# Cross-attention's projections on two groups of 64 rows instead of the whole array

**Trace summary.** How to read it: one execution, slowest core, us unless ns; L and a number is a source line. 1 busy time by engine, 2 the same in 40 slices (tenths; PEclk the granted TensorE clock), 3 DMA queues, 4 the chain that set the end, 5 groups by cost and what they waited for, 6 DMA issues and landing times. The chain is left out here.

```text
span 2602.5 us, 69702 instructions
## 1 busy us (share of the span) xinstructions
PE 2523.7 (97%) x25942; PEld 1799.7 (69%) x25942; DVE 2095.8 (81%) x7982; ACT 2111.1 (81%) x3232; POOL 128.9 (5%) x274
## 2 busy tenths in 40 slices
PE   6999999999999999999999999999999999988987
PEld 3777777777777777777777777777677776766654
DVE  6888888888888888888888888888888888744776
ACT  5888888888888888888888888888888888857872
POOL 0000000000000000000000000000000000020000
PEclk9999999999999999999999999999999999988898
DMA  2000000020000000020000000010000000110000
GB/s 97 10 10 11 11 11 11 6 66 19 11 11 11 11 9 11 11 76 8 8 11 9 11 11 11 26 58 11 11 11 7 9 11 8 38 39 1 1 7 10
DMA packets 56560, 47.40 MB, mean 18 GB/s; under 512 B 32992, under 2 KB 51456, under 8 KB 56192
## 3 DMA queue, kind: packets, MB, share of 16 engines
q1 hardware_dynamic: 56320, 45.10, 5.8%
HBM read 41.57 MB, written 3.51 MB: 17 GB/s over the span
## 5 line engine op out<-in xcount | busy, mean ns | idle before, releaser
L506 DVE MAX8 cand<-scores 128x8 f32<-128x128 f32 x4096 | 829.6, 277 | 239.4 <-issue 239.4
L550 DVE SCALAR_TENSOR_TENSOR probs<-scores,top,probs 128x1024 f32<-128x1024 f32 x512 | 648.1, 1294 | 74.9 <-POOLq L382 73.0
L704 ACT ACTIVATE probs<-scores,neg_max 128x1024 f32<-128x1024 f32 x512 | 589.7, 1163 | 1.8 <-DVE neg_max L526 1.8
L673 ACT ACTIVATE scores<-ring 128x1024 f32<-128x1024 f32 x512 | 503.6, 1024 | 8.3
L847 PE MATMUL ring<-keys,q_x 64*128 64x512 f32 x2048 | 508.2, 615 | 0.0
L870 PE MATMUL o_acc<-pt,values 128*64 128x128 f32 x8192 | 505.3, 276 | 0.0
L673 ACT ACTIVATE pt<-ring 128x1024 f32<-128x1024 f32 x512 | 499.5, 1041 | 2.8 <-PE ring L862 2.8
L814 PE MATMUL ring<-wv_x,ctx_sb 128*128 128x128 f32 x4096 | 493.1, 279 | 0.1
L814 PEld LDWEIGHTS ring<-wv_x,ctx_sb 128*128 128x128 f32 x4096 | 469.0, 192 | 27.8 <-issue 26.6
L806 PE MATMUL ring<-ctx_sb,wk_x 128*128 128x512 f32 x1024 | 468.8, 601 | 7.7 <-issue 7.7
L870 PEld LDWEIGHTS o_acc<-pt,values 128*64 128x64 f32 x8192 | 443.6, 137 | 17.2
(11 more groups left out here) (194 smaller groups left out, 1549.8 us busy)
## 6 DMA issues: line engine op xcount, KB each, us to landing
ctx_sb<-ctx_t SPq DMA_DIRECT2D x16, 1024.0 KB, 5.2
wq_x<-w_pack SPq DMA_DIRECT2D x32, 128.0 KB, 2.3
wk_x<-w_pack SPq DMA_DIRECT2D x32, 128.0 KB, 2.2
wv_x<-w_pack SPq DMA_DIRECT2D x32, 128.0 KB, 2.1
wo_x<-w_out SPq DMA_DIRECT2D x32, 128.0 KB, 2.0
w_rounded<-xq_first SPq DMA_DIRECT2D x30, 80.0 KB, 1.6
weights<-w_rounded SPq DMA_DIRECT2D x1, 2240.0 KB, 8.6
x_sb<-x SPq DMA_DIRECT2D x1, 1024.0 KB, 5.6
```

The costliest lines, as they stand in the source:

```text
L506: last = dve.max(cand[:, h, head, 8 * k:8 * k + 8], scores[:, h, head, k * GRP:(k + 1) * GRP])
L550: dve.scalar_tensor_tensor(out=probs[:, head, chunk], in0=scores[:, par, head, chunk], scalar=top[:, par, head, TOPK - 1:TOPK], in1=probs[ ...
L673: return act.activation(dst, src, ACT.Copy)
L704: act.activation(probs[:, head, chunk], scores[:, par, head, chunk], ACT.Exp, bias=neg_max[:, par, head:head + 1], scale=float(D) ** -0.5, ...
```

**Starting point.**

| | us |
|---|---|
| median of 3 runs | 2603.53 |
| the profiled execution | 2604.29 |
| its span | 2602.5 |
| TensorE busy (PE) | 2523.7 (97%) |
| weight loads (PEld, beside PE) | 1799.7 (69%) |
| VectorE busy (DVE) | 2095.8 (81%) |
| ScalarE busy (ACT) | 2111.1 (81%) |
| DMA, mean | 18 GB/s |
| L847 scores, 64x512, x2048 | 508.2 |
| L870 probabilities times values, x8192 | 505.3 |
| L814 V projection, 128x128, x4096 | 493.1 |
| L806 K projection, 128x512, x1024 | 468.8 |
| L797 Q projection, 128x256, x128 | 37.1 (32.8 + 4.3) |
| L885 flag sum, 128x64, x128 | 17.6 |

**Task.**

```python
# x: (4, 256, 256), ctx: (4, 4096, 256), 16 heads of 64 channels, float32
q = (layernorm(x) @ Wq).reshape(b, t, H, D).transpose(0, 2, 1, 3) * inv_temp
k = (ctx @ Wk).reshape(b, s, H, D).transpose(0, 2, 1, 3)
v = (ctx @ Wv).reshape(b, s, H, D).transpose(0, 2, 1, 3)
scores = einsum('bhtd,bhsd->bhts', q, k) / sqrt(D)      # masked, where the mask is false
p = softmax(scores) where scores >= the 32nd largest of the row, else 0
p = p / (sum(p) + 1e-8)
x = x + einsum('bhts,bhsd->bhtd', p, v) reshaped to (b, t, 1024) @ Wo
```

**Change tried.** Each projection is computed on two groups of 64 rows at a time: the lower group takes the first 512 of 1024 keys, the upper one the other 512, and each passes through all 256 channels in four steps of 64. Context, weights and normalised rows are laid out for that (four quarters of 64 channels, present in both groups of partitions for the weights), with more and smaller transfers; the rows of the batch at work are copied by DMA into the first 128 columns of xnT. The flag sum and Q are computed on two groups as well, and ScalarE reads them from two places. The spare buffer of the top-k fallback is halved (SLOW).

```diff
-SLOW = 2048
+SLOW = 1024
...
-    xnT = sb("xnT", [P, 2, B * T])
-    wq_sb = sb("wq_x", [P, 2, P])
-    wk_sb = sb("wk_x", [P, 2, P])
+    xnT = sb("xnT", [P, 4, B * P])
+    wq_sb = sb("wq_x", [P, 4, P])
+    wk_sb = sb("wk_x", [P, 4, P])
...
+    def group(half):
+
+        return slice(half * D, (half + 1) * D)
...
+        def quarters(dst, half, i):
+
+            return dst[group(half), 2 * i:2 * i + 2, :].rearrange("r c n -> r (c n)")
+
         def load_weights(p):
-            sp.dma_start(wq_sb[:].rearrange("p c (h d) -> p c h d", h=2),
-                         w_pack[p, :, 0:WK].rearrange("p (c h u d) -> p c h u d", c=2, h=2, u=2)[:, :, :, 0, :])\
-                .then_inc(weights_in, 16)
-            sp.dma_start(wk_sb[:].rearrange("p c n -> p (c n)"), w_pack[p, :, WK:WT]).then_inc(weights_in, 16)
+            for half in range(2):
+                for i in range(2):
+                    sp.dma_start(quarters(wk_sb, half, i), w_pack[p, group(i), WK:WT]).then_inc(weights_in, 16)
+            for half in range(2):
+                for i in range(2):
+                    sp.dma_start(quarters(wq_sb, half, i).rearrange("r (c d) -> r c d", d=D),
+                                 w_pack[p, group(i), 0:WK].rearrange("r (c u d) -> r c u d", u=2, d=D)[:, :, 0, :])                        .then_inc(weights_in, 16)
...
         def load_ctx(b, n):
-            sp.dma_start(ctx_sb[:, :, n * WIDE_CH:(n + 1) * WIDE_CH],
-                         ctx_t[b, :, :, n * WIDE_CH:(n + 1) * WIDE_CH].rearrange("c p s -> p c s"))\
-                .then_inc(ctx_in[n], 16)
+            for half in range(2):
+                key = n * WIDE_CH + half * CH
+                for i in range(2):
+                    sp.dma_start(ctx_sb[group(half), 2 * i:2 * i + 2, n * CH:(n + 1) * CH],
+                                 ctx_t[b, :, group(i), key:key + CH].rearrange("c r s -> r c s")).then_inc(ctx_in[n], 16)
...
+            if g % NB == NB - 2 and g + 2 < PAIRS:
+
+                sp.wait_ge(ring_full, at(g, ("X", 1, 0)) + 1)
+                row = (g // NB + 1) * P
+                sp.dma_start(xnT[:, :, 0:P], xnT[:, :, row:row + P]).then_inc(rows_in, 16)
...
-                ins = act.activation(flags[:], src[0:1, 768:768 + 2 * NG], ACT.Copy, accum_out=flag_sum[:])
+                ins = act.activation(flags[:], src[0:1, :].rearrange("p (a n) -> p a n", a=2)[:, :, DM + P:DM + P + 2 * NG],
+                                     ACT.Copy, accum_out=flag_sum[:])
...
-        def project_q(g, dst):
-            row = (g // NB) * T
-            for c in range(2):
-                last = pe.matmul(dst, wq_sb[:, c, :],
-                                 xnT[:, c, row:row + T] if isinstance(g, int) else xnT[:, c, bass.ds(row, T)],
-                                 start=(c == 0), stop=(c == 1))
+        def project_q(g, slot, at):
+
+            pe.wait_ge(rows_in, (g // NB) * 16 + 16)
+            for j in range(4):
+                for half in range(2):
+                    last = pe.matmul(ring[slot][:, half * CH + at:half * CH + at + P], wq_sb[group(half), j, :],
+                                     xnT[group(half), j, 0:P], start=(j == 0), stop=(j == 3))
             return last
 
         def project_k(n, slot):
-            for u in range(WIDE_CH // 512):
-                for c in range(2):
-                    key = n * WIDE_CH + u * 512
-                    last = pe.matmul(ring[slot][:, u * 512:(u + 1) * 512], wk_sb[:, c, :], ctx_sb[:, c, key:key + 512],
-                                     start=(c == 0), stop=(c == 1))
+            for j in range(4):
+                for half in range(2):
+                    last = pe.matmul(ring[slot][:, half * CH:(half + 1) * CH], wk_sb[group(half), j, :],
+                                     ctx_sb[group(half), j, n * CH:(n + 1) * CH], start=(j == 0), stop=(j == 3))
             return last
 
         def project_v(n, slot):
-            for i in range(WIDE_CH // P):
-                for c in range(2):
-                    key = n * WIDE_CH + i * P
-                    last = pe.matmul(ring[slot][:, i * P:(i + 1) * P], ctx_sb[:, c, key:key + P], wv_sb[:, c, :],
-                                     start=(c == 0), stop=(c == 1))
+            for i in range(CH // P):
+                for j in range(4):
+                    for half in range(2):
+                        key, dst = n * CH + i * P, half * CH + i * P
+                        last = pe.matmul(ring[slot][:, dst:dst + P], ctx_sb[group(half), j, key:key + P],
+                                         wv_sb[group(half), j, :], start=(j == 0), stop=(j == 3))
             return last
...
-                ins = pe.matmul(ring[slot][0:1, 768:768 + 2 * NG], ones[:], over[:].rearrange("p a n -> p (a n)"),
-                                start=True, stop=True)
+                for half in range(2):
+                    at = half * CH + DM + P
+                    ins = pe.matmul(ring[slot][:, at:at + 2 * NG], ones[group(half), :].broadcast_to((D, P)),
+                                    over[group(half)].rearrange("p a n -> p (a n)"), start=True, stop=True)
             if h and (not isinstance(g, int) or g + 1 < PAIRS):
-                pe.wait_ge(weights_in, 48 * (g + 2))
-                ins = project_q(g + 1, ring[slot][:, 256:256 + T])
+                pe.wait_ge(weights_in, 16 * 9 * (g + 2))
+                ins = project_q(g + 1, slot, DM)
```

More of the change, by code:

```diff
@@ L147, in build @@
         shared = {name: ctx.enter_context(nc.sbuf_tensor(name, shape, F32)) for name, shape in (
-            ("x_sb", [P, B * TT, DM]), ("ident", [P, P]), ("ctx_sb", [P, 2, S]), ("encoding", [P, TT, DM]),
+            ("x_sb", [P, B * TT, DM]), ("ident", [P, P]), ("ctx_sb", [P, 4, S // 2]), ("encoding", [P, TT, DM]),
             ("xq_first", [P, TT, DM]), ("cols", [P, 2, 4]), ("rby_sb", [P, 3]), ("logit_scale", [P, 1]),
@@ L152, in build @@
         room = shared["ctx_sb"]
-        late = {name: room[:, c, at:at + n].rearrange("p (c n) -> p c n", c=k) for name, c, at, n, k in (
-            ("wq_sb", 0, 0, 1024, 2), ("wk_sb", 1, 0, 1024, 2), ("wv_sb", 0, 1024, 512, 2), ("wo2_sb", 0, 1536, 512, 2),
-            ("rows", 1, 1024, 1024, 4))}
+        late = {"wq_sb": room[:, 0:2, 0:512], "wk_sb": room[:, 2:4, 0:512],
+                "wv_sb": room[:, 0, 512:1024].rearrange("p (c n) -> p c n", c=2),
+                "wo2_sb": room[:, 1, 512:1024].rearrange("p (c n) -> p c n", c=2),
+                "rows": room[:, 2:4, 512:1024].rearrange("p a (b n) -> p a b n", b=2)}
         with ExitStack() as inner:
@@ L174, in cross_attention @@
     WK, WT = 4 * P, 6 * P
-    xnT = sb("xnT", [P, 2, B * T])
-    wq_sb = sb("wq_x", [P, 2, P])
-    wk_sb = sb("wk_x", [P, 2, P])
+    xnT = sb("xnT", [P, 4, B * P])
+    wq_sb = sb("wq_x", [P, 4, P])
+    wk_sb = sb("wk_x", [P, 4, P])
     temps = sb("temps", [P, 2])
-    wv_sb = sb("wv_x", [P, 2, P])
+    wv_sb = sb("wv_x", [P, 4, P])
     wo_sb = sb("wo_x", [P, DM])
@@ L194, in cross_attention @@
     ones = sb("ones", [P, 1])
-    flags = sb("flags", [1, 2 * NG])
+    flags = sb("flags", [1, 2, 2 * NG])
     flag_sum = sb("flag_sum", [1, 1])
@@ L233, in cross_attention @@
                                   for i, k in ((0, 6), (6, 2), (8, 1), (9, 1)))
-    xn = probs[:, 1, 0:B * TT * DM].rearrange("p (i c) -> p i c", c=DM)
+    xn = probs[:, 1, 0:B * TT * DM].rearrange("p (b j t c) -> p b j t c", b=B, j=4, t=TT)
     ring = [psum(f"ring{i}", [P, 2 * CH]) for i in range(3)]
@@ L241, in cross_attention @@
     weights_in = sem("weights_in")
+    rows_in = sem("rows_in")
     weights_v_in = sem("weights_v_in")
@@ L274, in _ @@
     def _(sp):
+        def quarters(dst, half, i):
+            return dst[group(half), 2 * i:2 * i + 2, :].rearrange("r c n -> r (c n)")
         def load_weights(p):
-            sp.dma_start(wq_sb[:].rearrange("p c (h d) -> p c h d", h=2),
-                         w_pack[p, :, 0:WK].rearrange("p (c h u d) -> p c h u d", c=2, h=2, u=2)[:, :, :, 0, :])\
-                .then_inc(weights_in, 16)
-            sp.dma_start(wk_sb[:].rearrange("p c n -> p (c n)"), w_pack[p, :, WK:WT]).then_inc(weights_in, 16)
+            for half in range(2):
[5 more added lines that the diff above has]
+                                 w_pack[p, group(i), 0:WK].rearrange("r (c u d) -> r c u d", u=2, d=D)[:, :, 0, :])                        .then_inc(weights_in, 16)
             sp.dma_start(temps[:], w_pack[p, :, WT:WT + 2]).then_inc(weights_in, 16)
         def load_weights_v(p):
-            sp.dma_start(wv_sb[:].rearrange("p c n -> p (c n)"), w_pack[p, :, WT + 2:]).then_inc(weights_v_in, 16)
+            for half in range(2):
+                for i in range(2):
+                    sp.dma_start(quarters(wv_sb, half, i), w_pack[p, group(i), WT + 2:]).then_inc(weights_v_in, 16)
         def load_wo(p):
@@ L312, in _ @@
         sp.sem_inc(piece_out, 16)
+        sp.sem_inc(rows_in, 16)
         load_piece(0)
@@ L346, in _ @@
```

(51 more changed lines are left out.)

**Estimate beforehand.** The prediction took TensorE's own sequence as the bound. Seams of about 0.2 us each, removed in six stages, summed to 2.1 us a pair, 66 us over 32 pairs, giving 2540 us, between 2518 and 2582.

**Effect.** The kernel now needs 1.8% less time.

| | before | after |
|---|---|---|
| median | 2604.02 us (4 runs, 2600.28 to 2609.45) | 2557.51 us (4 runs, 2555.63 to 2560.07) |
| span of the profiled execution | 2602.5 us | 2558.3 us |
| TensorE busy | 2523.7 us | 2479.4 us |

The ratio is 0.982, with a 95% interval of 0.9801 to 0.984: the kernel is 1.8% faster. The span fell by 44.2 us and TensorE's busy time by 44.3 us, so the gain lies in TensorE's own sequence. TensorE's mean granted clock was 0.983 in both profiled executions.

A forecast was written before the change was run, and what follows sets the result against it.

The forecast's parts named there:

- TensorE's own sequence: Loop over head pairs: TensorE, busy 97% of the span with almost no waits, sets the pace, so its sequence decides.
- K costs the same on two groups: K chunk: eight passes of two 64-row groups cost what eight full passes do, 3.63 us a chunk; no gain expected.
- the way to a slower kernel: V chunks: small matmuls at 39 ns per 64 columns, 5.0 us instead of 3.85, near 2680 us; slower had chance 0.10.
- The smaller transfers: Loads: the extra and smaller transfers land long before they are needed, as the queues are nearly idle.
- passages from full rows to 64 rows: TensorE between stages of work: first weight loads are not pulled ahead there, as from K to the scores, 0.76 us idle.
- The sum: Seams removed per pair: one in each of four stages, three and four in two others; 2.1 us a pair, 66 us.
- what the forecast had put on them: Each seam on TensorE: about 0.2 us, 0.1 to empty the array and 0.1 of exposed loads.
- may give a little back: VectorE and ScalarE, at 81%, may return some of the gain as TensorE closes up; no size given.
- the gainers: Flag sum, output projection and K: by columns 0.11, 0.43 and 3.44 us, they take 0.21, 0.63 and 3.63.

**Why the prediction was right, and where it was mis-sized.**

**The main cause.** The kernel is 46 us faster because TensorE changes less often from one grouping of its array to another. In cross-attention the scores and the transposes run on two groups of 64 rows with all 128 columns, and the products of probabilities and values on 128 rows with 64 columns. The K and V projections stand between these products and the scores, and ran on 128 rows and 128 columns, a grouping of their own; now they have that of the scores. So the change behind each projection is gone, and so are those between the flag sum (of the top-k check), Q, output projection and K or V: 11 for each pair of heads. Each such change, or seam, costs about 0.2 us before anything is given back: some 0.1 us at the end of the work before (with V ahead of it in both kernels, K took 3.44 instead of 3.53 us to the start of the scores, with the same columns) and some 0.1 us of weight loads not pulled ahead (the scores took 1.72 instead of 1.82 us, with their code untouched). A tiny matmul on 128 rows put between projection and scores of the changed kernel, 192 times, brought it to 2647.5 us; the same work on two groups of 64 rows brought it to 2594.8 us. The 52.7 us between them are 384 changes of grouping, 0.14 us each; less than 0.2, as behind such short passes the scores' loads are mostly exposed even without a change (1.80 us). With K and V alone put back on 128 rows, and everything else left changed, the kernel took 2599.2 us against 2604.2 before: nearly the whole gain hangs on them.

The Trainium skill, "TensorEngine Tiling (Array Packing)", section "Key Properties", says that changing the tiling mode drains TensorE. The trace agrees: K gave up 0.1 us at its end when the scores behind it had the same grouping.

**What bounds the kernel.** The forecast took TensorE's own sequence as the limit. That held for the most part: span and busy time fell by the same 44 us. It did not hold for the transposes, which now wait for ScalarE (below).

**No gain inside the projections.** It said that K costs the same on two groups; K's busy time went from 468.8 to 467.0 us with twice the instructions. V, which had been named as the way to a slower kernel (its small matmuls at the transposes' rate, 5.0 us a chunk), took 3.67 us from start to start where K follows, as before. So the rate of 39 ns for each transpose was no price for V's 64-row matmuls, which stream 128 columns each.

**The smaller transfers.** They cost nothing that shows: HBM reads rose by 12.6 MB, and the only wait for a context load stands once, for 8.8 us, where TensorE's first K had to wait 7.7 us before.

**Which changes count: partly luck.** The forecast counted the seams that go away as passages from full rows to 64 rows. By rows alone, 10 of its 11 are such passages, but six new ones come in, one in each stage with a projection, where 64-row passes now follow the products on 128 rows. The sum left these out without a reason. In the four such stages of a pair without a flag sum they cost nothing extra because columns count as well as rows: TensorE had changed its grouping there before, from 128 rows by 64 columns to 128 by 128. K took 0.10 us longer behind the products than behind V before the change (3.63 against 3.53 us), when all of them used 128 rows, and 0.10 us longer after it (3.54 against 3.44).

**The size of the gain, the step that missed.** The sum said 2.1 us a pair, 66 us in all and 2540 us; measured were 1.35 us a pair, 43 us in the loop over pairs, and a median of 2557.5 us. The shortenings alone (K 0.48, V 0.29, scores 0.62, output projection 0.34, Q 0.11) come to 1.84 us a pair, so that the seams were worth about a tenth less than the forecast had put on them, 0.17 us each. Two things were taken off that. First, the transposes behind a projection and its scores took 1.22 to 1.25 us instead of 1.17 in six stages of a pair: 0.37 us a pair, and their busy time in the whole kernel rose by 11.1 us. They wait for ScalarE: the second of their two chunks writes into the PSUM tile that held the first scores, and it starts 0.145 us after ScalarE has copied these out, before the change as after it. Now that the scores are done 0.1 us sooner behind the projection, ScalarE is still copying the projection's tile out (1.02 us) when it could begin with them. With half of each V tile left in PSUM, a copy of 0.60 us, the transposes' time fell back to 1.17 us in the two stages where V stands before the scores, and stayed at 1.23 us in the four with K. The forecast had only said that the other engines "may give a little back", and its sum held no term for it; over 32 pairs it is 11.7 us of the 55 that the loop would have gained without it. Second, the flag sum went from 0.20 to 0.27 us, 0.14 us a pair, where the forecast counted it among the gainers: it now has four instructions instead of two. Which part of that is the doubled instructions, which the wider weights and which its new neighbours was not tried.

**What to carry to other kernels.**

Where small float32 matmuls in a row use the array in different groupings, by rows or by columns, look at each change of grouping and not only at the columns streamed: here each cost about 0.2 us at first, and a matmul that itself gains nothing from 64 rows was worth rewriting because its neighbours use them. List the changes before and after, those that come in as well as those that go. Count the seam that stays, too: one short stray matmul on full rows in between brought back two of them. And when an engine at 97% closes up, ask which buffer it now reaches too early; here a fifth of the gain went into waiting for a PSUM tile, although the engine that empties it was busy for only 82% of the span.

**What was not expected of the hardware.**

A change of columns alone cost the weight loads their lead, too: in the kernel before, V's first loads behind products on the same 128 rows but 64 columns came only as V started, those of K behind V 0.11 us ahead. In these traces weight loads come at most one pass ahead, so how well they hide depends on the length of that pass, even without a change of grouping: behind passes of 16 columns on the same 64 rows the scores took 1.80 us, behind K's passes of 512 columns 1.72, and behind a change of grouping 1.82. And two streams of 64-row matmuls with 128 columns kept the pace of full rows: 64 instructions of V in 3.67 us, 57 ns each, against 32 in the same 3.67 us before.
